# Source numbers for the duplicate test of the last message stage: from memory by broadcast in place of a copy and turns on TensorE

### What is the reference?

```python
def _L3_gnn_ref(x, edge_index, edge_attr, W1, b1, W2, b2):
    row = edge_index[0]          # src
    col = edge_index[1]          # dst
    msg = jnp.concatenate([x[row], x[col], edge_attr], axis=-1)
    h = jax.nn.relu(msg @ W1 + b1)
    msg_out = h @ W2 + b2
    out = jax.ops.segment_sum(msg_out, row, num_segments=x.shape[0])
    return out
...
x = _layernorm(x + _L3_gnn_ref(x, edge_index, edge_attr_64, ...), axis=-1)
```

### What does the change do?

In the setup the source numbers are turned once, 128 and 68 rows of 128 numbers, and stored to memory as `src_rows`. In the last message stage SyncE loads the four rows of a group to all partitions by a broadcast transfer (`ids`, two buffers), and the test reads those in place of PSUM. `srep`, its copy and its four turns per group go, and `dedup` runs in the same step as `spread_rows` rather than one later.

```diff
+        src_rows = dram("src_rows", (J, P))
+        srcT = sb("srcT", [P, 2, P])
-        srep = bufd[:, ET:2 * ET, :]
+        ids = [bufc[:, 0:ET, :].rearrange("p j q -> p (j q)"), bufd[:, ET:2 * ET, :].rearrange("p j q -> p (j q)")]
...
-        MV = 1 + ET + 11
+        MV = ET + 11
...
             dve.wait_ge(s_eset, 1)
+            c.inc(v.tensor_copy(srcT[:, 0, :], PS[2][:, 0:P]))
+            c.inc(v.tensor_copy(srcT[0:J - P, 1, :], PS[2][0:J - P, P:2 * P]))
+            mark["srcT"] = c.n
...
                 sj = src_f[:, bass.ds(back(g) * ET, ET)]
-                c.inc(v.tensor_copy(srep, sj.unsqueeze(2).broadcast_to([P, ET, P])))
-                mark["srep"] = c.n
-                hold(dve, s_m1, g + 1)
+                hold(dve, s_id[b], r * 16 + 16)
                 if not first:
                     hold(dve, s_mp, g - 1)
                 for j in range(ET):
                     c.inc(v.tensor_scalar(same[:, b, j * (ET + 1):(j + 1) * ET, :].rearrange("p n q -> p (n q)"),
-                                          PS[3][:, j * P:ET * P], src_f[:, bass.ds(back(g) * ET + j, 1)], None,
+                                          ids[b][:, j * P:ET * P], src_f[:, bass.ds(back(g) * ET + j, 1)], None,
                                           ALU.is_equal))
...
-            skewed(dve, [(spread_rows(5), 0), (dedup, 1)])
+            skewed(dve, [(spread_rows(5), 0), (dedup, 0)])
...
+            t.transpose(PS[2][:, 0:P], src_f[:, 0:P], ident[:])
+            t.transpose(PS[2][0:J - P, P:2 * P], src_f[:, P:J], ident[:])
...
-                hold(pe, s_mv, g * MV + mark["srep"])
...
-                    t.transpose(PS[2][0:64, at], eab[:, b, i, :], ident[:])
-                    last = t.transpose(PS[3][:, at], srep[:, i, :], ident[:])
+                    last = t.transpose(PS[2][0:64, at], eab[:, b, i, :], ident[:])
...
+            sp.wait_ge(s_vset, mark["srcT"])
+            sp.dma_start(src_rows[0:P, :], srcT[:, 0, :]).then_inc(s_srows, 16)
+            sp.dma_start(src_rows[P:J, :], srcT[0:J - P, 1, :]).then_inc(s_srows, 16)
...
+            def spread_ids(g, b, r, first):
+                if not first:
+                    hold(sp, s_mv, g * MV - (2 * MV - mark["same"]))
+                sp.dma_start(ids[b], src_rows[bass.ds(back(g) * ET, ET), :].rearrange("j p -> (j p)").unsqueeze(0).broadcast_to(
+                    [P, ET * P])).then_inc(s_id[b], 16)
             sp.wait_ge(s_xout, 64)
-            skewed(sp, [(load_raw(5, t3), 0), (edge_attr, 0)])
+            sp.wait_ge(s_srows, 32)
+            skewed(sp, [(load_raw(5, t3), 0), (spread_ids, 0), (edge_attr, 0)])
```

More of the change, by code:

```diff
@@ L419, in build @@
         s_el = two("s_edge_attr_loaded")
+        s_srows = sem("s_src_rows_stored")
+        s_id = two("s_src_rows_spread")
         s_ma = sem("s_message_act")
@@ L2056, in _ @@
             all_of(s_el, 16)
+            all_of(s_id, 16)
 def kernel(**inputs):
```

### What did one profiled run look like?

How to read it: one execution, slowest core, us unless ns; L and a number is a source line. 1 busy time by engine, 2 the same in 40 slices (tenths; PEclk the granted TensorE clock), 3 DMA queues, 4 the chain that set the end, 5 groups by cost and what they waited for, 6 DMA issues and landing times. The chain is left out here.

```text
span 5600.7 us, 69216 instructions
## 1 busy us (share of the span) xinstructions
PE 2431.1 (43%) x13019; PEld 2039.2 (36%) x13019; DVE 3492.6 (62%) x12007; ACT 1993.4 (36%) x4948; POOL 3841.8 (69%) x3768
## 2 busy tenths in 40 slices
PE   4776000244444444456426654545100008888820
PEld 4665000234444444446315544434100005555610
DVE  1001978899999999646787657767544435555544
ACT  1111000356565655623215544434222222222256
POOL 5777883788888888556225557777677775777654
PEclk9999999877777777779756556666555558999965
DMA  2222022233333333322102227756433333333356
GB/s 71 79 79 69 10 72 81 98 133 138 137 133 137 135 140 132 119 79 76 42 23 90 85 94 219 224 154 187 135 113 113 113 93 61 62 63 61 59 162 216
DMA packets 326447, 600.23 MB, mean 107 GB/s; under 512 B 60813, under 2 KB 171830, under 8 KB 326324
## 3 DMA queue, kind: packets, MB, share of 16 engines
q1 hardware_dynamic: 228008, 460.18, 23.7%
q0 software_dynamic: 91296, 113.23, 10.0%
q10 hardware_dynamic: 7020, 25.60, 1.2%
HBM read 266.87 MB, written 335.97 MB: 108 GB/s over the span
## 5 line engine op out<-in xcount | busy, mean ns | idle before, releaser
L1081 ACT ACTIVATE work<-ps 128x512 f32<-128x512 f32 (+2 forms) x919 | 450.2, 532 | 881.3 <-PE ps L1376 219.3
L1775 POOL DMA_INDIRECT work<-t,gsrc x588 | 635.3, 1080 | 181.2 <-issue 167.6
L1478 PE MATMUL ps<-ident,H 128*128 128x128 f32 x1176 | 216.3, 345 | 1044.8 <-ACT H L1081 542.9
L1695 POOL TENSOR_TENSOR rs<-rs,half 128x8 f32<-128x8 f32 (+1 forms) x392 | 571.7, 1458 | 41.2
L1478 PEld LDWEIGHTS ps<-ident,H 128*128 128x128 f32 x1176 | 174.7, 179 | 1073.2 <-issue 1051.9
L1692 POOL TENSOR_SCALAR rs<-mvs 128x8 f32<-128x8 f32 (+1 forms) x343 | 190.8, 556 | 511.2 <-DVE mvs L574 504.7
L1656 POOL DMA_INDIRECT work<-t,gsrc x392 | 403.3, 1029 | 172.3 <-issue 103.0
L571 DVE BATCH_NORM_STATS2 st<-H 128x6 f32<-128x128 f32 x1960 | 402.4, 277 | 137.5 <-DMA H<-acc 112.3
L1867 POOL DMA_INDIRECT acc<-work,idx_add x196 | 309.5, 1579 | 183.9 <-ACT work L1081 134.2
L1081 ACT ACTIVATE H<-ps 128x512 f32<-128x512 f32 (+1 forms) x392 | 223.9, 602 | 550.4 <-PE ps L1349 481.9
L1349 PE MATMUL ps<-wext,H 128*128 128x130 f32 x2352 | 378.8, 304 | 0.0
(11 more groups left out here) (312 smaller groups left out, 8471.8 us busy)
## 6 DMA issues: line engine op xcount, KB each, us to landing
t<-work SPq DMA_DIRECT2D x144, 520.0 KB
t<-H SPq DMA_DIRECT2D x96, 512.0 KB, 2.6
work<-t SPq DMA_DIRECT2D x84, 455.0 KB
work<-t SPq DMA_DIRECT2D x147, 256.0 KB, 2.9
sums_now<-work SPq DMA_DIRECT2D x84, 448.0 KB, 2.8
t<-work SPq DMA_DIRECT2D x56, 455.0 KB, 3.2
H<-in_x SPq DMA_DIRECT2D x48, 512.0 KB
acc<-H SPq DMA_DIRECT2D x48, 512.0 KB, 3.7
```

Source lines behind the costliest of these rows:

```text
L1081: a.activation(to, of, ACT.Copy).then_inc(sem_, 1)
L1478: last = t.transpose(PS[q][:, i * P:(i + 1) * P], xi, ident[:])
L1695: c.inc(q.tensor_tensor(rs[:, w, u, 0:n], rs[:, w, u, 0:n], half[:, 0:n], ALU.pow))
L1775: q.indirect_dma_start(out=got[:, n % 3, i, :], out_offset=None, in_=t2[k - 2][:, :], in_offset=bass.IndirectOffsetOnAxis(ap=gsrc[:, lo + ...
```

### How long did it take before?

| | |
|---|---|
| median of three runs | 5616.42 us |
| the profiled execution's own time | 5602.71 us |
| its span in the profile | 5600.7 us |
| busy over the span | PE 2431.1, DVE 3492.6, ACT 1993.4, POOL 3841.8 us |
| busy in 4800 to 5200 us, within the last message stage | PE 350.84, DVE 214.22, ACT 108.46, POOL 282.04 of 400 us |
| granted TensorE clock there, and share of the DMA engines | 0.96, 0.36 |

### Did it help?

The edit hardly moved the run time (-0.47%).

The changed kernel takes 5596.99 us, the median of 20 runs, against 5624.94 us of the kernel before, also of 20 runs: ratio 0.9953, 95% interval 0.9942 to 0.9963, about 28 us less. The two profiled executions differ by only 1 us (spans 5600.7 and 5599.7 us), since the profiled one of before was a quick one among its runs and the one of after was not. So the stage is compared, not the spans; each of its lengths is that of one execution. The first view is that of the index tile, one line from each kernel: the scatters of the last message stage, ns of one as min/median/max, and the start of the first and of the last.

The account below looks back on a forecast made before the run. The prediction took a GpSimd and TensorE ring to bind the last message stage. Savings of 10 to 20 and 5 to 8 us, less 1 to 2 for setup and 2 to 4 for transfers, made about 19: 5597 us, range 5570 to 5622.

Parts of the forecast that it names:

- The ring: Last message stage: a ring through GpSimd and TensorE binds, closing once in two groups, 29.5 to 30 us together.
- Removing four of sixteen turns: TensorE's turns in the ring: 0.2 to 0.4 us less per group, 10 to 20 us over 49 groups.
- The VectorE copy and waits: Last message stage: of TensorE's 51 us waiting for the VectorE copy, only 5 to 8 us come back.
- The sum: Whole kernel: the savings less the added costs come to about 19 us less, giving 5597 us.
- The broadcast loads: One 256 KB load per group, issued about a group ahead: 2 to 4 us for getting in the gathers' way.
- The stronger fear: Loads delay scatters and gathers, VectorE's tests delay GpSimd: 1.5 us more per ring, 37 us cost, giving 5634 us.

### Why the total held and its terms did not

A turn below is a transpose on TensorE. The ring is the path on which the last message stage waits, closed once in two groups: a *way* from the copied sums over four scatters, four gathers and the last landing to TensorE's first turn, and TensorE's *pass* over turns and products to the next copied sums. The table has the whole rings on the chain of waits between 4700 and 5330 us of one profiled execution each (us, means); where that chain stays on TensorE over several groups no ring is counted. The last column counts the passes by what they lost against one at the full clock, which takes 12.62 us with sixteen turns and 12.18 with twelve.

| kernel | rings | way | pass | lost nothing / 1.3 to 1.6 / 2.2 to 2.6 |
|---|---|---|---|---|
| before | 20 | 15.84 | 13.93 | 5 / 10 / 5 |
| changed | 21 | 15.45 | 13.19 | 5 / 16 / 0 |
| changed, profiled again | 20 | 15.54 | 13.63 | 0 / 18 / 2 |
| changed, four turns put back | 21 | 15.58 | 15.09 | 0 / 1 / 20 |
| changed, copy and waits put back | 20 | 16.12 | 14.54 | 0 / 1 / 19 |
| changed, twelve idle turns ahead of the waits | 13 | 15.70 | 12.19 | 13 / 0 / 0 |

**The main cause.** The kernel became faster because both parts of this ring became shorter: the way by 0.3 to 0.4 us, since TensorE no longer waits for the VectorE copy, and the pass by 0.3 to 0.7 us, by the four turns taken out and by less of it at the low clock. Each alone does not do it. With only the turns put back the kernel took 5623.47 us, with only the copy and its waits 5626.64 us, against 5620.04 us of the kernel before and 5586.53 us of the changed one on the same chip, and in both nearly every pass lost over 2 us to the low clock. The clock's share is shown directly: with twelve idle turns per group filling the idle stretches ahead of the passes the granted clock was 1.00 in place of 0.94, the products of a pass ended after 11.95 us in place of 13.32, the stage took 667.0 us in place of 697.4 and the kernel 5566.39 us, ratio 0.9896 to the kernel before against 0.9947. The Trainium skill, page "TensorE: Matmul & The Clock Gate", section "HAM oscillation — how this bites in real kernels", describes a matmul kernel that waits for a transfer in every tile and starts each tile at half rate again. This trace agrees in the main, with 0.50 after most of the long waits and 1.00 once the waits were filled; but in the profile of the changed kernel five of 21 passes kept the full clock, one of them after an idle stretch of 3.81 us.

**What binds the stage: right.** The prediction named this ring, at 29.5 to 30 us. Before the change way and pass are 29.77 us together in the mean; in 12 of the 20 rings the way went over VectorE's copy and in 8 over the gathers. After the change it goes over the gathers every time, 15.5 us of way and 13.5 us of pass in the ring shown, 29 us. Four idle turns per group put ahead of the waits for the gathers, outside the ring, cost nothing (ratio 0.9941 against 0.9947 for the changed kernel), and behind the waits they cost everything (1.0007).

**Removing four of sixteen turns, forecast at 10 to 20 us: the term that was mis-sized.** With the four turns alone put back the kernel took 37 us more than the changed one. The prediction priced turns at the pitch they had and took the rest of TensorE's pass as fixed. The pass is not fixed: after an idle stretch of 3.6 us TensorE was granted 0.50, its lower level of 1.2 GHz, and then 0.66 in the next 4 us. With the turns in, both turns and following products ran slow and a pass took 15.16 us; without them mostly only one of the two did, and it took 13.53. Of that 1.63 us the turns themselves are 0.85, the clock on other work the rest.

**The VectorE copy and waits, forecast at 5 to 8 us: also mis-sized.** It was right that TensorE's wait for VectorE, 51 us, would turn into waits for the gathers: 78 us are waited for them after. But with copy and waits alone put back, turns left out, the kernel took 40 us more than the changed one. The turns then start 16.04 us after the sums instead of 15.55, and the pass takes 14.67 us instead of 13.53, again with turns and products both slow. The first of these, 0.5 us a ring, is the price of the wait itself, by estimate 12 us over the 24.5 rings of 49 groups; the second, the larger, is the clock. Where the gathers came last all the same, the first turn started 0.86 to 0.89 us after their landing with the wait for the copy in TensorE's queue, and 0.66 to 0.69 us without it, in the changed kernel and with the turns put back.

**The sum: close by luck, and by terms that do not add.** The prediction added separate savings to 19 us (the middles of its terms give 17), and the medians moved by 28. That its 5597 us met the measured 5596.99 is luck: the gain was 9 us larger than forecast, and the 5616.42 us it was taken from, the median of three runs, lay 8.5 us below the 5624.94 of twenty. Nor is the gain the sum of the 37 and 40 us that the two halves cost when put back: each of them takes the whole of it away. In the profiles the stage went from 712.5 us to 684.0 and, in a second profile of the changed kernel, 697.4.

**The broadcast loads, 2 to 4 us: near enough.** With every load made twice the ratio was 0.9948 against 0.9947 and the stage 1.1 us longer. The stronger fear, 37 us from delayed transfers and GpSimd operations, did not come: gathers took 1011 ns against 1006 and scatters 1618 against 1583.

**Left open.** What sets how long the low clock lasts within a pass was not isolated: with turns back it lasted longer after an idle stretch of 3.6 us than in the changed kernel after 4.0 us. The kernel before shows both kinds in one execution. Two of its passes, 12.62 us from first turn to copy and 15.16 us, the latter as with only the turns put back:

```profile
4940.73 0.30 PE ps L1588
...
4944.72 8.42 PE ps L1349 x32
...
4953.35 0.61 ACT work L1081
```

```profile
5206.15 0.45 PE ps L1588
...
5209.80 11.30 PE ps L1349 x49
...
5221.31 0.61 ACT work L1081
```

The four ring passes from 5206 us on, as far as the table reaches, were all of the long kind. That is why its profiled stage, 712.5 us, is shorter than the 730.1 and 729.5 us of the two kernels with one half put back, while the medians of all three lie within 7 us: it is a mixture of the two, and the execution was a quick one. How the mixture lies in a median execution is not shown, and so neither is how the 28 us divide between way, turns and clock.

### What carries over to other kernels?

Where TensorE waits some microseconds in each round, price the work behind the wait at both clock levels, and ask what a removal does to the level and not only to the count: terms worked out one by one may not add. Work that depends on nothing belongs ahead of the wait, where here twelve useless turns per group made the kernel 0.5% faster still. And where two waits of one engine start from the same event, taking out the later one brings back only its lead over the other, here 0.5 us a ring, unless the clock moves with it.

### What was not expected of the hardware?

VectorE's equality test of 128x512 numbers took 751 ns from PSUM and 487 ns from SBUF, and that of 128x128 numbers 342 and 282 ns. Rows of the kernel before, by shape, 4700 to 5300 us:

```profile
L1041 DVE TENSOR_SCALAR H<-ps,src_f 128x512 f32<-128x512 f32 x40 | 30.0, 751 | 134.5 <-PE ps L1591 134.5
...
L1041 DVE TENSOR_SCALAR H<-ps,src_f 128x128 f32<-128x128 f32 x40 | 13.7, 342 | 0.0
```

The same of the kernel after:

```profile
L1046 DVE TENSOR_SCALAR H<-work,src_f 128x128 f32<-128x128 f32 x42 | 11.9, 282 | 0.0
```

Per element beyond the first 128 that is (751 - 342) / 384 = 1.07 ns from PSUM and (487 - 282) / 384 = 0.53 ns from SBUF, half. The Trainium skill, page "VectorE: DVE Perf Modes", section "Why PSUM operands drop a tier", says that a PSUM operand caps fp32 at the 1x rate; this trace agrees, with a slope from PSUM that is twice the one from SBUF.

Twelve idle turns per group, 49 times over, cost nothing: ahead of the waits, they made the kernel 21 us faster than four did in the same place on the same chip (5566.39 and 5587.86 us), by keeping the granted clock at 1.00 in place of 0.96.
